# Two register loads made one, and the first expert products moved ahead of two transposes

## The edit

Three things change in the expert phases of both layers. The table instructions of DVE write pairs side by side: `tab_ex` holds the entries of `tab_e` and `tab_x` in turn, `tab_ga` those of `tab_g` and `tab_a`. `table_values` reads eight entries with one load and hands out two lists of four. And PE's order at the start of a phase is another. The count of table instructions on DVE, the sizes of all matmuls and the main loop's order stay.

```diff
-        tab_e = sb("tab_e", [1, NU], I32)
-        tab_x = sb("tab_x", [1, NU], I32)
-        tab_g = sb("tab_g", [1, NU], I32)
-        tab_a = sb("tab_a", [1, NU], I32)
+        tab_ex = sb("tab_ex", [1, 2 * NU], I32)
+        tab_ga = sb("tab_ga", [1, 2 * NU], I32)
...
-        def table_values(engine, table, u, most):
+        def table_values(engine, table, u, most, most_first):
             n = min(4, NU - u)
             _, values = nc.values_load_multi_w_load_instructions(
-                table[0:1, u:u + n], engines=[engine], min_val=0, max_val=most,
+                table[0:1, 2 * u:2 * (u + n)], engines=[engine], min_val=0, max_val=most,
                 skip_runtime_bounds_check_because="the table's entries are clamped to this range")
-            return values
+            first = [nc.s_assert_within(x, 0, most_first, skip_runtime_bounds_check_because=
+                                        "the table's entries are clamped to this range") for x in values[0::2]]
+            return first, values[1::2]
...
-                TS(tab_e[:], unit_row[:, 1, :], float(P), None, ALU.mult).then_inc(table_ready, 1)
-                TS(tab_x[:], unit_row[:, 0, :], float(2 * P), None, ALU.mult).then_inc(table_ready, 1)
-                TS(tab_a[:], unit_row[:, 0, :], float(P), None, ALU.mult).then_inc(table_ready, 1)
+                TS(tab_ex[:, 0::2], unit_row[:, 1, :], float(P), None, ALU.mult).then_inc(table_ready, 1)
+                TS(tab_ex[:, 1::2], unit_row[:, 0, :], float(2 * P), None, ALU.mult).then_inc(table_ready, 1)
+                TS(tab_ga[:, 1::2], unit_row[:, 0, :], float(P), None, ALU.mult).then_inc(table_ready, 1)
...
-                TS(tab_g[:], unit_row[:, 1, :], float(NT * E), None, ALU.min).then_inc(table_ready, 1)
+                TS(tab_ga[:, 0::2], unit_row[:, 1, :], float(NT * E), None, ALU.min).then_inc(table_ready, 1)
...
-                        g = table_values(ENG.DVE, tab_g, u, NT * E)
-                        a = table_values(ENG.DVE, tab_a, u, (NT - 1) * P)
+                        g, a = table_values(ENG.DVE, tab_ga, u, (NT - 1) * P, NT * E)
...
-                    for k, (e, x) in enumerate(zip(table_values(ENG.PE, tab_e, u, (E - 1) * P),
-                                                   table_values(ENG.PE, tab_x, u, (NT - 1) * 2 * P))):
+                    for k, (e, x) in enumerate(zip(*table_values(ENG.PE, tab_ex, u, (NT - 1) * 2 * P, (E - 1) * P))):
                         e_of[u + k], x_of[u + k] = e, x
 
-                for i in range(3):
-                    turn(i)
+                turn(0)
                 pe.wait_ge(table_ready, 4 * (l + 1))
...
                 units(0)
-                for u in range(3):
-                    hidden(u)
+                hidden(0)
+                hidden(1)
+                turn(1)
+                hidden(2)
+                turn(2)
```

## The program it belongs to

```python
gate_logits = flat_x @ gate_w + gate_b                       # T x 8
top_w, top_idx = jax.lax.top_k(softmax(gate_logits), 2)
gate_output = (one_hot(top_idx) * top_w[..., None]).sum(-2)  # T x 8, two entries per token
h = gelu(einsum('td,edh->teh', flat_x, w1) + b1)             # 128 -> 512, per expert
expert_out = einsum('teh,ehd->ted', h, w2) + b2              # 512 -> 128, per expert
combined = einsum('ted,te->td', expert_out, gate_output)
```

## Where the time went without the edit

| | us |
|---|---|
| median of 3 runs | 639.23 (638.95 to 640.55) |
| the profiled execution, its own time | 636.95 |
| its span, first to last instruction | 635.2 |
| PE busy | 469.9 (74% of the span) |
| DVE busy | 449.4 (71%) |
| ACT busy | 390.2 (61%) |
| POOL busy | 190.3 (30%) |

### Its profile

The page is one execution under the profiler, slowest core; times in us unless marked ns, Lnnn a source line. Parts: engine busy times, 40 slices in busy tenths (PEclk is TensorE's granted clock), DMA queues, the critical chain, the costliest instruction groups (busy, mean ns, idle before and its releaser), DMA issues.

```text
span 635.2 us, 16711 instructions
## 1 busy us (share of the span) xinstructions
PE 469.9 (74%) x6007; PEld 412.2 (65%) x6007; DVE 449.4 (71%) x1206; ACT 390.2 (61%) x723; POOL 190.3 (30%) x226
## 2 busy tenths in 40 slices
PE   4699992005999999998955595701299999999964
PEld 3466672004999999998634375600289999999963
DVE  3899559696677777767578279659947777666653
ACT  1326686730777777876558835666057777777743
POOL 9200002004333775433210000200253367733430
PEclk9899997555999999999976697955579999999997
DMA  9933203221111111040220000012111111100008
GB/s 177 265 138 80 70 9 125 79 79 31 29 25 25 46 49 37 24 159 19 82 90 2 0 1 1 1 54 64 53 40 28 25 36 46 45 25 26 23 30 295
DMA packets 37666, 38.62 MB, mean 61 GB/s; under 512 B 5350, under 2 KB 28084, under 8 KB 37588
## 3 DMA queue, kind: packets, MB, share of 16 engines
q1 hardware_dynamic: 31796, 27.69, 15.3%
q0 software_dynamic: 5056, 9.76, 5.6%
q10 hardware_dynamic: 736, 0.11, 0.2%
HBM read 23.09 MB, written 12.09 MB: 55 GB/s over the span
## 4 chain that ended last, share of the span: by engine, by line
PE 63%; DVE 17%; ACT 11%; issue 3%; DMA 3%; POOL 1%; SPq 0%; DVEq 0%; POOLq 0%; ACTq 0%
PE bank L1508 8%; PE bank L1509 7%; PE bank L1510 7%; PE bank L1531 7%; PE bank L1528 7%; PE bank L1527 7%; PE bank L1388 4%; PE bank L1584 3%; PE bank L1462 3%; ACT slab_b L724 2%; ACT orelu L643 2%; PE bank L1429 2%; PE bank L1523 2%; DVE rows L1035 2%; DVE slab_b L1105 2%
## 5 line engine op out<-in xcount | busy, mean ns | idle before, releaser
L698 ACT ACTIVATE slab_c<-bank 128x512 f32<-128x512 f32 x198 | 118.3, 597 | 122.4 <-PE bank L1510 118.7
L1508 PE MATMUL bank<-slab_b,w1hi 128*128 x792 | 146.8, 222 | 8.9 <-issue 3.9
L1178 DVE SCALAR_TENSOR_TENSOR slab_c<-slab_c 128x512 f16<-128x512 f32 x198 | 135.8, 686 | 16.7 <-ACT slab_c L705 10.0
L1509 PE MATMUL bank<-slab_b,w1hi 128*128 x792 | 146.9, 223 | 0.0
L1510 PE MATMUL bank<-slab_b,w1lo 128*128 x792 | 146.9, 223 | 0.0
L499 POOL DMA_INDIRECT land<-routed,inv x72 | 77.7, 1079 | 153.1 <-DVE inv L1122 87.9
L705 ACT ACTIVATE slab_c<-slab_c 128x512 f16<-128x512 f32 x198 | 122.8, 621 | 0.0
L505 POOL DMA_INDIRECT expert_out<-slab_a,inv x72 | 84.4, 1172 | 96.7 <-DVE slab_a L1188 94.9
L1188 DVE SCALAR_TENSOR_TENSOR slab_a<-bank,gates,slab_a 128x128 f32 x198 | 69.1, 349 | 60.8 <-PE bank L1531 59.9
L1527 PE MATMUL bank<-w2hi,slab_c 128*128 x792 | 109.7, 219 | 0.0
L1528 PE MATMUL bank<-w2lo,slab_c 128*128 x792 | 109.7, 219 | 0.0
(11 more groups left out here) (267 smaller groups left out, 855.0 us busy)
## 6 DMA issues: line engine op xcount, KB each, us to landing
routed<-rows SPq DMA_DIRECT2D x8, 612.0 KB, 3.6
slab_c<-expert_out SPq DMA_DIRECT2D x8, 576.0 KB, 5.9
slab_b<-in_x_dram SPq DMA_DIRECT2D x8, 288.0 KB, 6.9
slab_a<-in_x_dram SPq DMA_DIRECT2D x4, 576.0 KB, 8.1
slab_d<-slab_c SPq DMA_DIRECT2D x32, 72.0 KB, 2.0
slab_d<-in_L_ffn_w_dram SPq DMA_DIRECT2D x1, 2048.0 KB
out_dram<-slab_a SPq DMA_DIRECT2D x3, 576.0 KB, 2.9
land<-routed,inv POOLq DMA_INDIRECT x72, 2.8
```

Of the source, the lines that this page charges most:

```text
L698: nc.scalar.activation(ring_h[:, u % 3, :], bank_h[u % 4][:], ACT.Gelu, scale=1.0 / (XS * WS_))\
L1178: STT(out=ring_hlo[:, u % 3, :], in0=ring_h[:, u % 3, :], scalar=HS, in1=ring_hhi[:, u % 3, :], op0=ALU.mult, op1=ALU.subtract).then_inc(h ...
L1508: mm(hv, hi[c], xhi, start=True, stop=False)
L1509: mm(hv, hi[c], xlo, start=False, stop=False)
```

## Forecast, written ahead of the run

The prediction took PE as the limit in the expert phases, with holes at its register loads; 13.5 us (Part 1) plus 1.0 us (Part 2) made 14.5 us off 639.23, so 624.7 us, range 621 to 634.

## Measured

The kernel now needs 1.2% less time.

The changed kernel took 631.88 us, the median of 4 runs (629.12 to 633.98), against 639.89 us, the median of 4 runs of the kernel before (638.95 to 640.93). The ratio is 0.9878, with a 95% interval of 0.985 to 0.9906: 1.2% less time, 7.8 us of 640. The forecast was 624.7 us with a range of 621 to 634. The direction held, the measured time lies inside the range, and the gain is little more than half of the forecast 14.5 us. The profiled execution took 629.12 us, with a span of 627.4 us.

What follows compares the result with a forecast made beforehand.

Steps and rivals of the forecast that it cites:

- The bound: In the two expert phases PE sets the pace and stands still at 47 of 48 load boundaries, 14.6 us in all.
- Part 1: At PE's load boundaries in both expert loops, one load in place of two closes holes and saves 13.5 us.
- d: Time a PE load of eight values takes beyond one of four; taken as 0.07 us, between 0 and 0.33.
- the forecast's own formula: At each PE load boundary the change gives back the hole, but at most 0.40 - d us.
- rival 1: A PE load of eight values costs much more; 634.9 us at d = 0.33, 628 to 637 between; chance 0.19.
- The forecast's own case: For the whole kernel, d up to 0.13 and the phase start within its bounds; 622 to 628 us, chance 0.65.
- A usable lead of 0.97 us: How far PE's sequencer was ahead of the matmuls when it came to the loads; only load time beyond it opens holes.
- the 48th boundary: The load boundary at layer 1's start, with PE still at half clock; the only one of 48 without a hole.
- Part 2: At each phase's start PE's new order brings the first product earlier; 0.5 us a layer, 1.0 in all, bounds -1.0 to +1.7.
- no wait that counts: At the phase start, `low(0)` ends some 0.2 us later, at about 160.4, and `output(0)` needs it at 160.4 to 161.
- Rival 2: Something other than PE's loads holds each group's first product, so only Part 2 is left; 638.2 us, chance 0.06.
- rival 3: One PE load of eight takes longer than two of four, from 0.74 us on; 646 us at 0.9 us, chance 0.04.

Runs made afterwards that it cites:

- e3: The changed kernel, but PE reads two units a load (four values, twice as many loads); 623.96 us, ratio 0.9766 to the kernel before.
- e2: The kernel before with only the pair tables and their single loads, PE's old start order kept; 632.72 us against 639.45, ratio 0.9888.
- e4: The changed kernel, but PE reads eight units a load (16 values, half as many loads); 638.33 us, ratio 0.9978 to the kernel before.
- e5: e3 with one unit a load on PE, two values each; 650.01 us, ratio 1.0166 to the kernel before.
- e9: e5 with four values in each load on PE, of which two are used; 681.72 us, ratio 1.0659 to the kernel before.
- e11: e3 with three units a load on PE, six values each; 671.18 us, ratio 1.0493 to the kernel before.
- e7: The kernel before with pair tables and single loads on DVE alone, PE as before; 639.05 us against 639.42, ratio 1.0.
- e1: The kernel before with only PE's new order at a phase's start, four tables kept; 638.7 us against 639.45, ratio 0.9985.
- e12: e3 with the phase start of the kernel before; 623.44 us, ratio 0.9746 to the kernel before.
- e6: The changed kernel, but DVE does `low(0)` ahead of the copy of tile 2; 631.97 us, ratio 0.9895 to the kernel before.

## Looking back

### Why the prediction was right and wrong

**The bound: right.** PE set the pace, and the holes at its loads were real time: e3, which closes them and changes nothing else in the main loop, takes 7.9 us off the changed kernel's phases. The holes at the changed kernel's 48 boundaries sum up to 9.6 us, of which e3 keeps 1.0 at the layers' first boundaries.

**Part 1: the mechanism right, one term too small.** The forecast set the added time of an eight-value load at d = 0.07 us, close to the even 0.33 us of the loads of four. It was 0.588 - 0.33 = 0.26 us, and this term is what made the forecast 7 us too low. With that the forecast's own formula gives back 0.40 - 0.26 = 0.14 us at each boundary, 6.6 us in all; the holes apart from each layer's first boundary went from 14.2 to 8.1 us, 6.1 us, and the phases of e2 show 6.1. This is rival 1, which had 0.19 and a span of 628 to 637 us. The forecast's own case, 622 to 628 us with a chance of 0.65, did not come; that the time lies inside the stated range is because the range reached into rival 1. The sign in favour of a low price, that 100 loads spread by only 10 ns, was none: the pieces' time is as even as a single trip's.

**The rule on the queue.** A usable lead of 0.97 us explains e3, e4, e5, e9 and e11 with one number; a lead of 1.8 us, the estimate from the Trainium skill's 64 entries (TensorE: Matmul & The Clock Gate, "Architectural detail: the array is 16x 32x32, not 1x 128x128"), would have left no hole in the kernel before nor in e5. The lead is a count and not a time: in the kernel before, 17 matmuls started between the start of the first load and the product, at all 48 boundaries. At full clock they take 0.98 us. At layer 1's first boundary the array was at half clock for part of them, and the same 17 took 1.31 us:

```profile
L297 PEldq TENSOR_LOAD <-tab_e x1: 333/333/333, 467.1 to 467.1; - x1
```

```profile
468.45 0.22 PE L1508 MATMUL bank<-slab_b,w1hi 128*128 x1
```

That covers the loads' 1.24 us, and it is why the 48th boundary had no hole. What sets the count to 17 no run here shows.

**Part 2: the parts right, the sum not.** The first product came at 154.16 (forecast 154.05), the hole ahead of the third unit was 0.66 us (0.7), the fourth unit started at 159.24 (159.2). What failed is the sentence on `low(0)`: "no wait that counts". It ended at 160.24, as forecast within 0.2 us, but PE's sequencer came no further than the matmul that waits for it. So its lead was only 9 matmuls, 0.53 us, when the next load began, and in layer 1 only 5 matmuls, 0.28 us; the holes were 0.56 and 0.71 us larger than the 0.14 of an ordinary boundary. In layer 0 this took the gain back: `low(0)` had ended at 160.22 before, and the fifth unit, which had started at 161.67, now started at 161.53, 0.14 us earlier for the 1.45 us by which the first product came earlier. In layer 1 the granted clock was full at 460.00, 2.8 us after the first product at 457.21; before, it was full at 467.8, 5.4 us after it (0.50 until then). Counted from the last table instruction the fifth unit came 0.9 us earlier there (7.79 us in place of 8.70); how much of that is the order's and how much the clock's, these runs do not separate. The order does not set the time of the rise alone: in e7, where PE's instructions are those of before, the clock was full 2.7 us after layer 1's first product. In the phases the new order brought 0.5 us in e1, 0.9 between e2 and the changed kernel, -0.2 between e12 and e3. The forecast said 1.0; all three are within the noise, so the size of part 2 stays open.

```profile
460.00:460.30 0.30, 0.15 (x2) 1.00 0.66 145
```

```profile
467.50:468.00 0.50, 0.50 (x9) 0.71 0.61 139
```

**The other rivals.** Rival 2 (the hole isn't the load's) falls with e3, rival 3 (slower) with the 0.588 us. No other engine took PE's place: no boundary in e3, apart from each layer's first and the one behind the wait that DVE's `prepare_1` work causes (0.63 us), has a hole over 0.05 us. Of the 7.8 us between the two profiled executions 7.0 lie in the phases and 0.8 between them; those 0.8 us are within what that stretch does by itself.

### What to carry to other kernels

Two short instructions made one save only what was a fixed cost of each; measure the merged one before counting on it, since here 0.26 of the 0.40 us that the second had cost went into its length. Where a sequencer feeds an engine, ask of each step on it not what it costs in sum but whether it fits into the lead: twice as many loads that fit were worth more than half as many that don't. And compare small changes over the stretch that they touch, when the rest of the program moves by more than they bring.

### What the runs showed of the hardware

- A register load of 4-byte values by TensorE's sequencer took time as if it went in pieces of four: 0.33, 0.588 and 1.136 us for 4, 8 and 16 values. Two values took 0.537 us, whether they started at a multiple of four or not, and four values whose start was no multiple of four took 1.00 us: the shape of a load can cost more than its count.
- The sequencer came at most 17 matmuls with their weight loads ahead of the array: 0.98 us at full clock, 1.31 us and, in e2, 1.59 us at layer 1's first boundary, where the clock was still half for part of them. One unit (1.4 us) after a hole it was again at least 0.88 us ahead: e9's aligned loads of 0.33 us follow holes of 0.55 us and leave at most 0.11.
- At the phase starts the load behind a matmul began only when the semaphore that the matmul waited for was up: at 160.30 for `low(0)` at 160.24, at 462.62 for 462.56 in layer 1. In e6, where `low(0)` ended at 158.68, the load began at 159.68, 17 matmuls ahead.
